# Attention stage: three window lifts on ScalarE, a regrouped VectorE program, and the product with the values turned round into two column halves

## What was changed

Three lifts (levels 3, 2, 1) are now made by ScalarE, where it was two; levels 2 and 1 are scaled there by 2 and 4, so that one VectorE instruction can take bit 3 of all three at once. VectorE's program is written out in a new order. The product with the values has the values as weights, 64 columns of the array for even key tiles and 64 for odd ones, with the probabilities streaming; the result comes out transposed and in two halves. ScalarE copies it out of PSUM (`halves_out`), and four products with two stacked identities (`fold_halves`) add the halves and turn them back. The transposition of tile t moves ahead of the table and the gate scores in TensorE's order, and ScalarE's order is changed too.

```diff
-LIFTED_BY_SCALAR = 2
+LIFTED_BY_SCALAR = 3
...
                 for m in range(TILES):
-                    last = nc.tensor.matmul(bank[:, 6, t * DH:(t + 1) * DH], probs_t[:, done % 2, m * P:(m + 1) * P],
-                                            v[:, slot, m, :], start=(m == 0), stop=(m == TILES - 1))
+                    half = m % 2 * DH
+                    last = nc.tensor.matmul(bank[half:half + DH, 6, t * P:(t + 1) * P], v[:, slot, m, :],
+                                            probs_t[:, done % 2, m * P:(m + 1) * P],
+                                            start=(m < 2), stop=(m >= TILES - 2), tile_position=(0, half))
...
+            def fold_halves(n):
+                pe.wait_ge(sig["av_out"], n + 1)
+                for t in range(UT):
+                    last = nc.tensor.matmul(bank[:, 6, t * DH:(t + 1) * DH], halves_t[:, t, :], fold[:], start=True,
+                                            stop=True)
+                last.then_inc(sig["folded"], 1)
...
                         if t:
                             apply(n, t - 1)
+                        turn(n, t)
+                        if t == 0 and n:
+                            fold_halves(n - 1)
                         if t == UT - 2:
...
                             gate_scores(n + 2, n)
-                        turn(n, t)
...
-                h = 1 << level
+                h, scale = 1 << level, float(1 << LIFTED_BY_SCALAR - level)
...
-                    last = nc.scalar.activation(windows[:, :, r, :], starts[:, :, r, :], ACT.Copy, bias=float(h - 1 - r))
+                    last = nc.scalar.activation(windows[:, :, r, :], starts[:, :, r, :], ACT.Copy, scale=scale,
+                                                bias=scale * (h - 1 - r))
...
+            def halves_out(n):
+                act.wait_ge(sig["av"], n + 1)
+                if n:
+                    act.wait_ge(sig["folded"], n)
+                nc.scalar.copy(halves_t[:].rearrange("p t q -> p (t q)"), bank[:, 6, :]).then_inc(sig["av_out"], 1)
...
                     lay(m, n, 5)
+                    if n:
+                        halves_out(n - 1)
+                    lift_by_scalar(n, 3)
+                    exponential(n, 0)
                     lift_by_scalar(n, 2)
+                    lay(m, n, 4)
                     lift_by_scalar(n, 1)
-                    exponential(n, 0)
-                    lay(m, n, 4)
-                    turned(n, 0)
                     exponential(n, 1)
                     lay(m, n, 3)
+                    turned(n, 0)
                     lay(m, n, 2)
                     exponential(n, 2)
+                    lay(m, n, 1)
                     turned(n, 1)
-                    lay(m, n, 1)
                     lay(m, n, 0)
...
+                lift(5)
+                link.tick(nc.vector.tensor_tensor(steps16[:, 1:WB, :], floors16[:, 1:WB, :], floors16[:, 0:WB - 1, :],
+                                                  ALU.subtract))
+                lift(4)
+                link.sync()
+                bit(slice(4, 5), 1 << 5)
+                pick(5)
+                bit(slice(3, 4), 1 << 4)
+                between(1)
+                pick(4)
+                dve.wait_ge(sig["counted"], g + 1)
+                nc.vector.tensor_reduce(flags[:, 1:2], bank[0:1, 7, 0:UT], AX.X, ALU.max).then_inc(sig["flag"], 1)
+                finish_last()
+                dve.wait_ge(sig["lifted"], (g + 1) * LIFTED_BY_SCALAR)
+                bit(slice(0, LIFTED_BY_SCALAR), 1 << LIFTED_BY_SCALAR)
+                pick(3)
+                between(2)
+                pick(2)
...
+                pick(1)
+                between(3)
+                link.sync()
+                pick(0)
...
             def finish(i, n):
...
-                dve.wait_ge(sig["av"], n + 1)
+                dve.wait_ge(sig["folded"], n + 1)
```

More of the change, by code:

```diff
@@ L1093, in build_attention @@
         out = sb("out", [P, 2, UT, DH])
+        halves_t = sb("halves_t", [P, UT, P])
+        fold = sb("fold", [P, DH])
         ident = keep["ident"]
@@ L1097, in build_attention @@
             "dve gate_sim tanhs gate tanhs_ahead gate_ahead scanned low counted flag floors16 lifted laid picked slants encoded filled "
-            "table table_out sim logits exp turned turned_out av out "
+            "table table_out sim logits exp turned turned_out av av_out folded out "
             "more_sim more_tanhs more_gate more_scanned more_low more_counted more_flag")
@@ L1395, in _ @@
                     extra(n + 1, n, n + 1, n + 1)
+                fold_halves(count - 1)
                 end_of_pass(pe, "tensor", i + 1, meet)
@@ L1514, in _ @@
                     extra(n, n + 1)
+                halves_out(count - 1)
                 end_of_pass(act, "scalar", i + 1, meet)
@@ L1543, in encode @@
                 dve.wait_ge(sig["floors16"], g + 1)
-                link.tick(nc.vector.tensor_tensor(steps16[:, 1:WB, :], floors16[:, 1:WB, :], floors16[:, 0:WB - 1, :],
-                                                  ALU.subtract))
                 def lift(level):
-                    if level <= LIFTED_BY_SCALAR:
-                        dve.wait_ge(sig["lifted"], g * LIFTED_BY_SCALAR + LIFTED_BY_SCALAR + 1 - level)
-                        return
                     starts, windows = window_starts(level)
@@ L1553, in lift, with bit, pick @@
                         windows, starts, lifts[:, level - 1].rearrange("p (i r) t -> p i r t", r=1 << level), ALU.add))
[L1555 to L1581, removed]
+                def bit(levels, value):
+                    link(nc.vector.tensor_scalar(lifted[:, levels], lifted[:, levels], value, None, ALU.bitwise_and))
+                def pick(level):
                     dve.wait_ge(sig["laid"], g * LEVELS + LEVELS - level)
@@ L1584, in encode @@
                     nc.vector.copy_predicated(out, mask_of(level), upper).then_inc(sig["picked"], 1)
+                lift(5)
[16 more added lines that the diff above has]
+                pick(2)
+                link.tick(nc.vector.tensor_scalar(
+                    flat(frac[:]).bitcast(I32), flat(posn[:]).bitcast(I32), FRACTION_BITS, OFFSET_BITS,
+                    ALU.bitwise_and, ALU.bitwise_or))
+                link.tick(nc.vector.tensor_scalar(odd[:], floors16[:], 1, None, ALU.bitwise_and))
+                pick(1)
+                between(3)
+                link.sync()
+                pick(0)
                 link.tick(nc.vector.tensor_tensor(passed[:, 0, :], floors16[:, 0, :], slope_rows[:, 0, :], ALU.mult))
@@ L1715, in _ @@
             link.tick(nc.vector.tensor_copy(pos[DH:P, 2, :], pos_diff[DH:P]))
+            for half in range(2):
+                rows = slice(half * DH, (half + 1) * DH)
+                link.tick(nc.vector.tensor_copy(fold[rows, :], ident[rows, rows]))
             link.sync()
```

## What the kernel has to compute

```python
G = jax.nn.sigmoid(sim)
P = jnp.flip(jnp.cumsum(jnp.flip(G, axis=-1), axis=-1), axis=-1)
P = jnp.minimum(P, T_MAX - 1)                     # T_MAX = 64
E = jnp.einsum('bnc,ct->bnt', q, pos_emb)
w = P - P_floor
cope = w * E_ceil + (1.0 - w) * E_floor           # E taken at ceil(P), floor(P)
...
sim = jnp.einsum('bid,bjd->bij', q, k) * scale    # q, k, v: [B*h, 1024, 64]
sim = sim + _cope(q, sim, pos_emb)
attn = jax.nn.softmax(sim, axis=-1)
out = jnp.einsum('bij,bjd->bid', attn, v)
```

## The kernel as it stood

| what | value |
|---|---|
| median of three runs | 3651.32 us (3650.96 to 3659.38) |
| the profiled execution | 3647.76 us |
| its span in the profile | 3646.0 us |
| TensorE busy / weight loads | 2813.8 us (77%) / 2097.1 us (58%) |
| VectorE busy | 2481.1 us (68%) |
| ScalarE busy | 1642.6 us (45%) |
| mean granted TensorE clock | 0.858 |

### One profiled run, no edit

How to read it: one execution, slowest core, us unless ns; L and a number is a source line. 1 busy time by engine, 2 the same in 40 slices (tenths; PEclk the granted TensorE clock), 3 DMA queues, 4 the chain that set the end, 5 groups by cost and what they waited for, 6 DMA issues and landing times. The chain is left out here.

```text
span 3646.0 us, 46590 instructions
## 1 busy us (share of the span) xinstructions
PE 2813.8 (77%) x17664; PEld 2097.1 (58%) x17664; DVE 2481.1 (68%) x4204; ACT 1642.6 (45%) x2294; POOL 222.8 (6%) x137
## 2 busy tenths in 40 slices
PE   4667667766846978877999799999978576887888
PEld 3456555545634656655666566666646355666666
DVE  3544454445348999999999799999999882323222
ACT  1222212222216757755777577777757461111111
POOL 0000000000010000100010000100101000000000
PEclk8788778878878889978988888888889787998999
DMA  3011101110132212211221212212212123131111
GB/s 109 18 34 52 52 6 46 52 48 7 49 86 39 42 22 42 41 23 22 42 41 24 41 24 42 41 23 42 41 23 41 21 42 88 41 79 45 41 41 44
DMA packets 301621, 151.29 MB, mean 41 GB/s; under 512 B 204643, under 2 KB 293094, under 8 KB 301030
## 3 DMA queue, kind: packets, MB, share of 16 engines
q1 hardware_dynamic: 301286, 147.39, 17.6%
HBM read 101.23 MB, written 46.14 MB: 40 GB/s over the span
## 5 line engine op out<-in xcount | busy, mean ns | idle before, releaser
L1256 PE MATMUL banks_at<-at_k,at_q 128*128 128x512 bf16 (+2 forms) x3126 | 620.0, 335 | 89.7 <-DVE at_minus_top L1693 87.4
L1349 PEld LDWEIGHTS banks_at<-at_v,at_probs_t 128*128 128x128 f32 x4096 | 510.0, 202 | 149.7 <-ACT at_probs_t L1474 95.4
L1349 PE MATMUL banks_at<-at_v,at_probs_t 128*128 128x64 f32 x4096 | 534.2, 287 | 12.1 <-DVE at_out L1702 6.9
L1462 ACT COPY at_routed<-at_routed 128x1024 f32<-128x1024 f32 x325 | 339.6, 1045 | 243.1 <-DVE at_routed L1584 243.1
L1256 PEld LDWEIGHTS banks_at<-at_k,at_q 128*128 128x128 bf16 x3126 | 247.5, 103 | 302.1 <-DVE at_minus_top L1693 117.3
L1584 DVE COPY_PREDICATED at_routed<-at_lifted,at_routed 128x1024 f32<-128x1024 int16 x260 | 342.8, 1318 | 21.5 <-ACT at_routed L1462 14.5
L1326 PE MATMUL banks_at<-at_slants,keep_ident 128*128 128x256 f32 x514 | 280.4, 635 | 91.5 <-DVE at_slants L1594 91.5
L1474 ACT COPY at_probs_t<-banks_at 128x1024 f32<-128x1024 f32 x256 | 257.0, 1004 | 145.9 <-PE banks_at L1337 145.9
L1693 DVE CUSTOM_DVE_ANT_0 at_logits<-banks_at,at_cope 128x1024 f32<-128x1024 f32 x256 | 311.3, 1216 | 2.2
L1467 ACT ACTIVATE at_logits<-at_logits,at_minus_top 128x1024 f32<-128x1024 f32 x256 | 293.6, 1147 | 4.6 <-DVE at_minus_top L1693 0.7
L1337 PE MATMUL banks_at<-keep_ident,at_logits 128*128 128x128 f32 x2048 | 290.8, 289 | 0.0
(11 more groups left out here) (286 smaller groups left out, 4300.2 us busy)
## 6 DMA issues: line engine op xcount, KB each, us to landing
at_k<-scratch_k SPq DMA_DIRECT2D x36, 384.0 KB, 5.1
scratch_q<-l_q SPq DMA_DIRECT2D x16, 768.0 KB, 5.8
scratch_k<-l_k SPq DMA_DIRECT2D x16, 768.0 KB, 5.3
l_w<-in_L_ffn_w SPq DMA_DIRECT2D x16, 704.0 KB, 4.9
at_q<-scratch_q SPq DMA_DIRECT2D x72, 128.0 KB, 3.2
at_q<-scratch_q SPq DMA_DIRECT2D x36, 256.0 KB, 4.0
at_k<-scratch_k SPq DMA_DIRECT2D x36, 256.0 KB, 5.8
at_v<-scratch_v SPq DMA_DIRECT2D x36, 256.0 KB, 6.0
```

The lines of the kernel that those rows point to most:

```text
L1256: last = nc.tensor.matmul(out, q[:, slot, tile, query_part, :], keys(key_part), start=(step == 0), stop=(step == len(PRODUCTS) - 1))
L1349: last = nc.tensor.matmul(bank[:, 6, t * DH:(t + 1) * DH], probs_t[:, done % 2, m * P:(m + 1) * P], v[:, slot, m, :], start=(m == 0), stop ...
L1462: nc.scalar.copy(out, lower).then_inc(sig["laid"], 1)
```

## A guess before measuring

VectorE was taken to set the attention's pace, busy 1571 of 1660 us. Saving 0.9 us less some 0.2 us of new waits gave 0.7 us over 64 rounds, 45 us off 3651: 3606 us, between 3575 and 3652.

## Measured

Faster: a run takes 1.8% less time than it did.

The changed kernel takes 3589.24 us (median of four runs, 3588.77 to 3593.58) against 3653.36 us: a ratio of 0.9824, 95% interval 0.9809 to 0.9839, 64 us less. The profiled execution has a span of 3588.0 us and a mean granted TensorE clock of 0.883.

What follows compares the result with a forecast made beforehand.

Steps and rivals of the forecast that it cites:

- VectorE's shorter program, 0.9 us a round: VectorE in each attention round: one lift (0.68 us) and two mask instructions (0.2 to 0.3 us) less, 58 us in all.
- Some 0.2 us of new waits for ScalarE's layouts: VectorE's predicated copies 4 and 3 wait 0.2 to 0.5 us longer for ScalarE's added work; some 0.2 us entered the sum.
- The product, 1.1 to 1.7 us, which "keeps the gates on time": TensorE's column-tiled product with the values: 1.1 to 1.7 us for 1.96 us, offsetting the later copy-out that delays the gates.
- The way to the slower side: Chain of ScalarE's later copy-outs, product and gates becomes longest: 0.6 us more per round, about 3690 us; slower, chance 0.12.

## Review

### Why the prediction was right, and where it was not

**VectorE's shorter program, 0.9 us a round.** Right, and a little low: an ordinary round is 1.03 us shorter, by the medians of 57 rounds (27.20 and 26.17 us). With the level-3 lift made by VectorE again the kernel took 3621.84 us against 3589.24, and with three masks in place of one 3609.91 us. The lift is worth 0.60 us a round, which had been put at 0.68, and the joined mask 0.40 us, which had been put at 0.2 to 0.3 us. A mask of 1024 elements takes 0.42 us and one of 3072 takes 0.95 us, so the first 1024 cost more than the rest: (0.95 - 0.42) / 2 = 0.27 us per further 1024. The Trainium skill, VectorE: DVE Perf Modes, section on the TRN2 errata, says that such instructions pay a fixed extra latency each, not a factor; the trace agrees, with a fixed part of about 0.15 us (0.42 less 0.27) in a mask.

**Some 0.2 us of new waits for ScalarE's layouts.** This term was mis-sized, and with the mask it is the main reason why the forecast was 45 us and not 64. In ordinary rounds the predicated copies waited 0.24 us before and 0.29 us now, so 0.05 us is new. ScalarE's eight added pieces and its copy fit between the last layout of one round and the first exponential of the next, which starts 2.3 us after the start of the floors, and 1.9 us after it without the pieces.

**The product, 1.1 to 1.7 us, which "keeps the gates on time".** The size was right at the low end, 1.09 us. The Trainium skill, TensorE: Matmul & The Clock Gate, section "Measured speedup vs the span model", gives 2.38 times for three column tiles of 32; here two of 64 columns took the product from 1.96 to 1.09 us, 1.8 times, the new form and its longer rows together. The fold took 1.00 us, as forecast. That the gates end level with VectorE before the change was right too (0.06 us ahead of it, median). But the reason given for the product was wrong, and this is the step that failed: the gates were not what VectorE would have waited for. With the product and its fold put back to the old form, and everything else changed, the kernel took 3684.72 us, slower than before the change. VectorE waited 1.4 or 3.3 us in 39 of 57 rounds, for the scores of the fourth query tile. And with the old product and 16 useless products a round beside it the kernel took 3589.36 us, with the gates only 0.14 us ahead of VectorE (0.90 us in the changed kernel): for the gates alone the old product would have done.

**What really happened to those 95 us.** The moments in a round are medians, counted from the start of the floors (VectorE's instruction that opens a round). The shorter program makes VectorE take the scores of the fourth tile sooner, at 15.9 us and not at 16.9 us. The changed order of ScalarE's program makes TensorE's first product with the values start later, at 10.6 us and not at 9.8 us; with the new product alone it stayed at 9.8 us, and with the old product in the changed orders it was 10.6 us. So what lies between, the product, a transposition and the scores, has 1.8 us less. There the old product just fits at full clock (2.4 GHz): of the 7.4 us that begin 10 us after the start of the floors, rounds with a granted clock of 0.93 to 1.00 took 26.1 to 26.5 us. At 0.77 they took 27.5 to 27.9 us, and at 0.50 (1.2 GHz) 29.4 to 29.6 us. Adding 16 useless products a round in TensorE's idle time, ahead of the stretch, kept the clock at 1.00 there, and the time fell from 3684.72 to 3589.36 us, with the old product in place. So the old product costs the time only where the clock falls.

In the changed kernel the clock was 1.00 in all 21 of these stretches between 1700 and 2300 us. It does fall there as well, but at the start of a round: over the first 8 us it was 0.79 in 12 of the 21 rounds, 0.60 in one, and 1.00 in eight. One round, its first 8 us and its stretch (the granted clock is the third number from the end; before it stand the busy times of TensorE, weight loads, VectorE, ScalarE and GpSimd):

```profile
1946.21:1954.21 8.00, 6.31 (x30) 4.51 (x31) 7.90 (x13) 7.11 (x19) 0.00 (x0) 0.79 0.00 0
...
1956.21:1963.61 7.40, 6.12 (x55) 4.30 (x56) 7.12 (x10) 5.85 (x7) 0.25 (x1) 1.00 0.06 14
```

The kernel before was alike, with a lower clock at the start: 0.59 to 0.79 over the first 8 us, and 1.00 in this stretch, in all 20 rounds. Its scores were done 2.0 us before VectorE took them, so the low clock at the start cost it nothing that shows. One of its rounds:

```profile
1997.64:2005.64 8.00, 7.32 (x29) 4.62 (x29) 7.86 (x13) 5.59 (x11) 0.00 (x0) 0.59 0.01 3
...
2007.64:2015.04 7.40, 7.32 (x72) 5.81 (x72) 7.02 (x10) 4.43 (x7) 0.00 (x0) 1.00 0.81 175
```

In the kernel with the old product, TensorE's longest wait ahead of the stretch was 1.95 us in the round that was looked at, and it waited 1.16 us more just before the first product. The Trainium skill, TensorE: Matmul & The Clock Gate, section "HAM oscillation — how this bites in real kernels", describes a kernel whose clock falls anew in every step because TensorE waits for its data; the trace agrees in kind, in most rounds and with waits for ScalarE and VectorE of 1 to 2 us in place of waits for DMA.

**The way to the slower side.** It was described as a chain over ScalarE's later copy-outs, the product and the gates, 0.6 us a round more, ending at 3690 us. The kernel with the old product ended at 3684.72 us. That the numbers are close is luck: its loss was not 0.6 us in every round but nothing in some, 1.4 us in others and 3.3 us in the rest, by the clock, and at the scores and not at the gates. What kept the change from it was named, the new product; what the product is needed for was not foreseen.

**The main cause:** the change saves 64 us because VectorE, which paces a round, has one lift (33 us) and two mask instructions (21 us) less, and it can use them only because TensorE delivers the scores in time, with the clock at 1.00 in the stretch that ends in them. The new product alone took 3658.92 us against 3654.53, no gain; the new programs of the three engines without the new product and its fold lost 30 us.

**What stays open.** Why the clock falls in that stretch with the old product and at the start of a round with the new one is not shown. Whether the fold, which stands in a gap of TensorE, or the form of the product keeps the clock up there was not separated. The useless products stood at two places, and which of them was needed was not tried. The new orders of TensorE and ScalarE were never run by themselves, so what they cost or give is not known. The lift and the masks make 53 of the 64 us; the rest is not attributed.

### What to carry to other kernels

When the pacing engine gets less to do, look at the engine that is nearly as busy, and at its granted clock by stretch of a round, not as a mean: its slack was made of the time that you have just taken away. If rounds of the same work have two or three distinct lengths, set each beside the clock of one fixed stretch of it. Idle time of TensorE was not free here where it came ahead of work that VectorE waited for: work without a use made the kernel 95 us faster there, while doubling the product inside the stretch made the changed kernel 58 us slower. A saving on TensorE has to be tried together with the change that needs it: alone, this one gave nothing.

### What was not expected of the hardware

- 16 products a round without a use (about 1.03 us for eight) made the kernel 95 us faster, 3684.72 to 3589.36 us. TensorE was busier (1334 us of 1540, against 1282) at a higher clock (0.96 against 0.88).
- In the kernel with the old product the clock of the same stretch was 1.00, 0.77 or 0.50 from round to round, with the same instructions in the same order, and rounds of 26.4, 27.6 and 29.4 us went with them. The mean clock of the attention, 0.88, is above that of the kernel before, 0.87, which is faster: the mean does not show where the clock is low.
- A heavy DMA share at the same time (0.93 against 0.06) changed nothing in these stretches.
